# 150 matmuls with unread results between the routing's last count and the first sorted block

## The diff under test

TensorE runs 48 matmuls ahead of its wait for `leaf_ready`, 14 behind each tree's 7 register loads, and 60 behind those. Each is of f32, has 128 rows, 128 weight columns and 256 moving columns, and writes the same bank, whose result nothing reads.

```diff
+            def keep_running(n):
+                for _ in range(n):
+                    nc.tensor.matmul(o_ps[:, 0:KD * 128], node_sb[:, 0, :], node_sb[:, :, :].rearrange("p k n -> p (k n)"),
+                                     start=True, stop=True)
+
+            keep_running(48)
             pe.wait_ge(leaf_ready, TREES)
-            words = [word for tree in range(TREES) for word in load_leaves(pe.engine, tree)]
+            words = []
+            for tree in range(TREES):
+                words += load_leaves(pe.engine, tree)
+                keep_running(14)
+            keep_running(60)
```

## The computation

```python
for _ in range(DEPTH):                                  # 4 levels
    score = jnp.einsum('nd,nd->n', xf, node_w[cur]) + node_b[cur]
    cur = 2 * cur + 1 + (score >= 0).astype(jnp.int32)
leaf = cur - N_NODES
sel = jax.nn.one_hot(leaf, N_LEAVES, dtype=xf.dtype)
hidden_all = jax.nn.relu(jnp.einsum('nd,ldh->lnh', xf, w1) + b1[:, None, :])
out = jnp.einsum('lnh,lho->no', hidden_all * sel.T[:, :, None], w2) + sel @ b2
...
attn = jax.nn.softmax(jnp.einsum('bqd,bkd->bqk', q, k) * scale, axis=-1)
h = h + jnp.einsum('bqk,bkd->bqd', attn, v)
```

## The kernel as it stood

| what | before |
|---|---|
| time, median of 3 (lowest to highest) | 646.46 us (645.71 to 647.21) |
| the profiled execution's own time | 644.47 us |
| its span | 642.5 us |
| its mean granted TensorE clock | 0.95 |
| TensorE busy (PE) | 569.3 us, 89% |
| VectorE busy (DVE) | 369.2 us, 57% |
| ScalarE busy (ACT) | 245.2 us, 38% |
| GpSimd busy (POOL) | 204.0 us, 32% |

### One profiled run, no edit

One profiled execution on the slowest core, in us unless ns is written; L12 is line 12 of the kernel. 1 busy time (PEld: TensorE's weight loads), 2 busy tenths in 40 slices (PEclk: granted clock), 3 DMA queues, 4 the chain that ended last, 5 costly groups with the idle time before them and its releaser, 6 DMA issues.

```text
span 642.5 us, 12459 instructions
## 1 busy us (share of the span) xinstructions
PE 569.3 (89%) x4535; PEld 522.1 (81%) x4535; DVE 369.2 (57%) x876; ACT 245.2 (38%) x524; POOL 204.0 (32%) x171
## 2 busy tenths in 40 slices
PE   4699999999999999999999999882029999999886
PEld 4689999999899989999899998771029988888784
DVE  5577385657666484746757675747214545555355
ACT  5263143413342133413343143330006656666462
POOL 2042011201230030300310056021777777457173
PEclk9699999999999999999999999996559999999889
DMA  9699400200002000100000000048349999999346
GB/s 333 232 386 386 167 2 1 87 1 2 1 1 87 1 2 1 44 2 1 2 1 1 1 1 2 2 135 256 115 156 308 309 302 335 327 282 298 110 122 180
DMA packets 59382, 79.96 MB, mean 124 GB/s; under 512 B 6937, under 2 KB 50313, under 8 KB 58745
## 3 DMA queue, kind: packets, MB, share of 16 engines
q1 hardware_dynamic: 52988, 64.03, 29.9%
q0 software_dynamic: 6336, 15.15, 8.1%
HBM read 41.54 MB, written 37.62 MB: 123 GB/s over the span
## 4 chain that ended last, share of the span: by engine, by line
PE 80%; DVE 6%; POOL 4%; DMA 3%; issue 3%; ACT 3%; SPq 0%; DVEq 0%; ACTq 0%; POOLq 0%
PE bank L1135 16%; PE bank L1124 10%; PE bank L1176 9%; PE bank L1093 8%; PE bank L1148 7%; PE bank L1357 7%; PE bank L1342 6%; PE bank L1164 6%; PE bank L1332 3%; POOL xs L534 3%; DMA ys<-over_y 2%; PE bank L1407 2%; PE bank L1387 1%; PE bank L1205 1%; PE bank L1363 1%
## 5 line engine op out<-in xcount | busy, mean ns | idle before, releaser
L1135 PE MATMUL bank<-sb_xT,sb_arena 128*128 128x448 f32 (+1 forms) x576 | 120.7, 356 | 3.2 <-DVE sb_v_sb L781 1.9
L589 ACT ACTIVATE sb_q_pad<-bank,sb_cols_sb 64x448 fp32r<-64x448 f32 (+1 forms) x96 | 57.5, 599 | 160.1 <-PE bank L1135 159.5
L1135 PEld LDWEIGHTS bank<-sb_xT,sb_arena 128*128 128x128 f32 x576 | 99.4, 190 | 12.3 <-issue 3.8
L791 DVE SCALAR_TENSOR_TENSOR sb_q_pad<-bank,sb_cols_sb,sb_q_pad 64x448 fp32r<-64x448 f32 (+1 forms) x96 | 61.8, 644 | 65.6 <-ACT sb_q_pad L589 64.4
L1007 DVE COPY over_xsT<-bank 128x256 f32<-128x256 f32 x105 | 44.5, 424 | 67.3 <-PE bank L1332 64.3
L534 POOL DMA_INDIRECT xs<-over_xn_all,sb_x_raw x66 | 62.5, 947 | 40.2 <-DVE sb_x_raw L989 20.4
L1176 PE MATMUL bank<-sb_arena,sb_pairT 128*112 128x256 f32 x528 | 73.6, 287 | 0.0
L1332 PE MATMUL bank<-sb_id_sb,over_xs 128*128 128x128 f32 x210 | 41.2, 278 | 35.7 <-DMA over_xs<-xs 35.7
L1124 PE MATMUL bank<-sb_arena,sb_xT 128*112 128x256 f32 x528 | 68.7, 287 | 1.5 <-DVE sb_xT L774 1.4
L1176 PEld LDWEIGHTS bank<-sb_arena,sb_pairT 128*112 128x112 f32 x528 | 64.5, 175 | 6.1 <-issue 0.4
L1332 PEld LDWEIGHTS bank<-sb_id_sb,over_xs 128*128 128x128 f32 x210 | 29.7, 144 | 46.1 <-DMA over_xs<-xs 36.0
(11 more groups left out here) (112 smaller groups left out, 883.1 us busy)
## 6 DMA issues: line engine op xcount, KB each, us to landing
xs<-sb_xT SPq DMA_DIRECT2D x3, 4480.0 KB, 26.0
over_xs<-xs SPq DMA_DIRECT2D x105, 128.0 KB
ys<-over_y SPq DMA_DIRECT2D x105, 128.0 KB
sb_x_raw<-x SPq DMA_DIRECT2D x11, 672.0 KB, 6.1
sb_h_all<-weights SPq DMA_DIRECT2D x9, 512.0 KB, 5.3
over_w<-w SPq DMA_DIRECT2D x3, 1056.0 KB
over_w<-w SPq DMA_DIRECT2D x3, 1040.0 KB
out<-over_out SPq DMA_DIRECT2D x5, 448.0 KB, 3.4
```

Of the source, the lines that this page charges most:

```text
L589: last = nc.scalar.activation(q_pad[rows, 0, j % 2, 0:nt, half, :], qk_banks(nt, j)[0][rows, 0:nt * R].rearrange("p (t r) -> p t r", r=R), ...
L791: last = nc.vector.scalar_tensor_tensor(q_pad[rows, 1, j % 2, 0:nt, half, :], qk_banks(nt, j)[0][rows, 0:nt * R].rearrange("p (t r) -> p t ...
L1135: last = nc.tensor.matmul(bank[:, 0:nt * R], in_w(at, k, 128 * j, 128, a), xT[:, b, k, 0:nt * R], start=(n == 0), stop=(n == 5))
```

## Expected

TensorE was taken to bound the kernel from the first sorted block on: 31 us later start, plus 3 for register loads, minus 2.3 for clock and 1.5 for waits, is 30 us; 646.5 becomes 676.5 us, range 671 to 684.

## On the chip

Slower: a run takes 4.2% more time than it did.

| what | before | after |
|---|---|---|
| time, median of 4 (lowest to highest) | 646.09 us (644.14 to 647.21) | 672.71 us (670.67 to 674.98) |
| ratio, with its 95% interval | | 1.042 (1.037 to 1.046) |
| the profiled execution's own time | 644.47 us | 672.26 us |
| its span | 642.5 us | 670.2 us |
| its mean granted TensorE clock | 0.95 | 0.98 |

The kernel became 26.6 us slower. TensorE's busy time rose by 64.5 us, the span only by 27.7 us: the rest of the fillers' time fell into the old gap. This is TensorE's timeline after (start, us, instruction, idle before), where the earlier trace rows show before. L1349 is the filler; L1357 of before is L1368 here.

What follows compares the result with a forecast made beforehand.

Steps and rivals of the forecast that it cites:

- The price of a filler: TensorE's f32 matmul of 256 columns, sized from a block's last matmul: 0.43 us at full clock, 0.85 us at half.
- The fillers' end: Fillers from 442 us end near 508.5 us, 31 us behind the sorted blocks' old start at 477.68 us.
- The 21 register loads: Loads between TensorE's fillers: 3 us of VectorE's 9.3 us estimated as not hidden behind queued matmuls.
- The clock's gain: First sorted blocks: fillers keep the clock up, so 5.8 us to the steady rhythm becomes some 3.5, saving about 2.3 us.
- Small waits that vanish: In the blocks: with the scatters further ahead, some of TensorE's small waits vanish, about 1.5 us saved.
- The way to not slower: Fillers under 0.24 us each all end inside the 35.7 us gap, giving 644.2 us; chances: faster 0.04, within 0.2% 0.01.

## Review

### Why the prediction was right, and where its terms were off

The main cause of the slowdown is that the fillers' own length exceeds the gap. TensorE had 36 us between the routing's last count and the first sorted block; 150 f32 matmuls of 256 columns hold it for 67.4 us (441.4 to 508.8 us). The blocks start 31.1 us later, and TensorE bounds the kernel from there on. The prediction said so: fillers are free until the first sorted block's load lands, and all behind that moves the end. It gave 676.5 us (671 to 684); measured were 672.7 us, 26.6 us over before.

Runs that cut the fillers show it. With the last 60 left out the kernel took 648.1 us, with 72 in all 644.8 us, with 150 of half the columns 647.8 us, against 645.0 us before on the same chips. Loss in proportion to all fillers, also those inside the gap, would have left 661 us with 90 fillers and 659 us with 72. What counts is where the last filler ends, not how many there are.

Point by point:

- **The price of a filler.** The prediction read 0.43 us from the distance of a block's last matmul to its successor. It holds: 47 fillers at full clock took 20.45 us, and with 60 fillers less the blocks started 25.8 us sooner, counted from the first filler. The Trainium skill, "FP8 and Floating Point Precision", section "TensorE Precision Notes", states four passes through the array for true FP32. An estimate from it is 4 x 256 columns at 2.4 GHz, 0.427 us; the trace's 0.43 us agrees.
- **The fillers' end.** Predicted were 508.5 us without the register loads, from 442 us, 5 us at half clock and 144 fillers at full clock; the blocks started at 508.8 us. The prediction's 61.5 us for the 144 is a slip of its sum, as 144 x 0.43 is 61.9 us; it changes nothing here.
- **The 21 register loads, +3 us: the term that was mis-sized.** With them TensorE reads the numbers of the blocks' leaves, 7 for each tree. They cost nothing that shows: 67.5 us of fillers with the loads among them, 67.8 us with all of them moved behind the last filler. The prediction took VectorE's 9.3 us, where nothing was queued, and guessed that a third would stand bare. But the leaf words came at about 454 us, when the first 48 fillers were not yet through, and 14 more stood ahead of the second and of the third tree's loads. The loads do cost when nothing is queued: moved behind the last filler they left TensorE idle for 4.6 us, and the kernel took 677.6 us, 5 us more; with only 24 fillers ahead of the wait the first 7 stood bare for 2.9 us. The Trainium skill, "TensorE: Matmul & The Clock Gate", gives TensorE's queue a depth of 64 in the table at its head. A filler has two weight loads and two matmuls in the trace, so by that page 16 fillers could be queued, an estimate of 6.9 us of cover. The run with all loads at the end shows less, 4.1 to 4.7 us, and the run decides.
- **The clock's gain, -2.3 us.** It measured -1.9 us: the first blocks need 3.93 us at full clock and 5.86 us where they start at half. That they had been loaded ahead is not the reason: with the register loads behind the last filler they were too, but started behind a pause of 4.6 us, at a clock of 0.55, and needed 5.70 us.
- **Small waits that vanish, -1.5 us.** The sum came out partly by luck. In the two profiled executions 0.8 us lie between the steady rhythm and the last transposes, where TensorE's waits for ScalarE's copies fell from 1.3 to 0.5 us. The other 0.7 us lie behind the blocks, where the prediction named nothing. That the scatters, being further ahead, are the reason was not tested.
- **The way to not slower** was a filler under 0.24 us. At half the columns a filler did take 0.22 us, and even that kernel stayed 2.8 us over before. Its first 48 fillers ended at 454.3 us, just as the leaf words came, so 3.5 us of register loads stood bare, and the clock behind them was 0.72 in 458 to 464 us.

The sum of the two profiled executions: blocks' start +31.1, first blocks -1.9, rest of the blocks -0.8, behind the blocks -0.7, together +27.7 us, the difference of the spans.

The clock's gain alone is small. 74 fillers that cover the register loads and end at 476.4 us, ahead of the first sorted block, gave 644.0 us against 645.0 us, ratio 0.9984 (0.9973 to 0.9995). At the steady rhythm it led by 1.65 us; at the last block's transposes the lead was gone. Its trace has a 1.75 us wait on ScalarE and two blocks at half clock behind it, 1.7 us longer together than two at full clock. That these took the lead is likely, not shown by a run.

### What to carry to other kernels

Size a filler from a row of the same type and column count, multiply by the number, and compare with the gap as the trace has it; anything behind the gap's end is paid where the engine bounds what follows (here 31.1 us, of which 3.4 us came back). What a warm clock can give back is no more than the half-clock stretch at the start of the next stage (here 1.9 us), and later waits can take part of that. Register loads between fillers are free only while enough longer work is queued ahead of them, so put more fillers ahead of a wait than the wait alone needs: 24 and 48 short ones ended just as the wait did, 32 of the long ones covered the loads.

### What the runs showed of the hardware

- A register load on TensorE costs about 0.41 us when nothing is queued (7 in 2.90 us), close to VectorE's 0.44 us (21 in 9.3 us), and nothing that shows when enough fillers are queued. In the run with all loads at the end 4.1 to 4.7 us of them passed under the fillers ahead, an estimate from these prices and the 4.59 us left idle.
- The clock fell behind short pauses of TensorE. Behind a pause of 3.19 us a stretch of 6 us had 0.72; behind 4.59 us one had 0.55. Behind a wait of 1.75 us inside the blocks, with shorter ones around it, a stretch of 10 us had 0.83, and behind one of 1.58 us too; behind one of 1.18 us in the kernel with 72 fillers it stayed at 1.00. In after, whose longest wait inside the blocks was 0.5 us, it stayed at 1.00 from 452 us to the end of the blocks.
- Weight loads of fillers hide behind their matmuls even at 128 moving columns: 0.22 us for a filler whose two weight loads are recorded at about 0.19 us each.
